# One MoE block: X normalised in place with the router logits out of the attention product, and the last layer norm's inverse roots as powers on GpSimd

## The diff under test

The front is rewritten. X is overwritten with its normalised values, and the later stages multiply by scales kept per token (x_std, x_eps, u_rstd) where the old value is needed. The gate weights are multiplied into the mixer, so that the logits come out of 16 more products with the turned X behind the attention product; the turning of u and its copies go. The staging buffer has two sides of 8 tiles; the raw weights have three slots in place of two. Of the 48 fills four go with each batch's mixer, so 16 come before the last attention product and 32 behind it (before: 12 a batch). The loops over the batches are written out. In the end stage the inverse root, which was a logarithm and an exponential on ScalarE, is a power on GpSimd, and the last sum multiplies X by x_std.

```diff
 # VectorE
+            def norm_of(b):
+                dve.wait_ge(x_rstd_ready, b + 1)
+                for j in range(TB):
+                    n = b * TB + j
+                    dve.tensor_scalar(tile_x(b, j), tile_x(b, j), x_mean[:, n:n + 1], x_rstd[:, n:n + 1],
+                                      ALU.subtract, ALU.mult).then_inc(xn_ready, 1)
...
+            def routes_added(b):
+                dve.wait_ge(routed, b + 1)
+                link(dve.tensor_tensor(logits[:], routes[:, :, E:2 * E], by_tile(att_scale[:, :]), ALU.mult), apart)
+                link(dve.tensor_tensor(logits[:], logits[:], routes[:, :, 0:E], ALU.add), apart)
+                dve.sem_inc(routes_read, 1)
...
+            def low_rows(b, j):
+                n = b * TB + j
+                dve.wait_ge(hi_staged, n + 1)
+                own = stage[:, b % 2, j, 0:D].bitcast(F16)
+                dve.scalar_tensor_tensor(out=own[:, D:2 * D], in0=tile_x(b, j), scalar=u_rstd[:, n:n + 1],
+                                         in1=own[:, 0:D], op0=ALU.mult, op1=ALU.subtract).then_inc(staged, 1)
...
+            def routing(b):
+                attention_added(b)
+                routes_added(b)
+                mark_tokens(b)
+                u_variance(b)
+                choose(b)
+                gates_of(b)
+                mark_gates(b)
...
+            for b in range(B - 1):
+                norm_of(b + 1)
+                routing(b)
+                places_of(b)
+                softmax_max(b + 1)
+                for j in range(3):
+                    low_rows(b, j)
+                softmax_scale(b + 1)
+                for n in range(2):
+                    low_weights(EARLY * (b + 1) + n)
+                for j in range(3, TB):
+                    low_rows(b, j)
+                if b + 2 < B:
+                    norm_stats(b + 2)
+                for n in range(2, EARLY):
+                    low_weights(EARLY * (b + 1) + n)
+            routing(B - 1)
+            low_weights(EARLY * B)
+            low_weights(EARLY * B + 1)
+            places_of(B - 1)
+            low_rows(B - 1, 0)
+            low_rows(B - 1, 1)
+            for j in range(2, TB):
+                low_weights(EARLY * B + j)
+                low_rows(B - 1, j)
+            for n in range(EARLY * B + TB, FILLS):
+                low_weights(n)
...
 # TensorE
+            def mix(b):
+                turn(b, 0) if b else None
...
+                square(halves(5), gram, wks).then_inc(prod_done, 1)
...
+                square(halves(4), wqs, prod).then_inc(scores_done, 1)
...
+                for n in range(2):
+                    turn_weights(EARLY * b + n)
+                pe.wait_ge(probs_ready, b + 1)
+                square(halves(5), probs, wos).then_inc(prod_done, 1)
...
+                square(halves(4), wvT, prod).then_inc(mixer_done, 1)
+                pe.wait_ge(prod_gate_copied, b + 1)
+                square(gate_halves(mixer_gate), wvT, prod_gate, slice(0, E)).then_inc(mixer_gate_done, 1)
+                for n in range(2, EARLY):
+                    turn_weights(EARLY * b + n)
...
             def attend(b):
...
+                for j in range(TB):
+                    for c in range(C):
+                        last = pe.matmul(routes[:, j, :], xnT[:, c, j * P:(j + 1) * P], route[:, c, :],
+                                         start=(c == 0), stop=(c == C - 1))
+                last.then_inc(routed, 1)
...
+            mix(0)
+            for b in range(B - 1):
+                attend(b)
+                gram_of(b + 1)
+                mix(b + 1)
+            attend(B - 1)
+            for n in range(2):
+                turn_weights(EARLY * B + n)
+            ranks_of(B - 1)
+            for n in range(EARLY * B + 2, FILLS):
+                turn_weights(n)
...
 # GpSimd
+            for b in range(B):
+                for j in range(TB):
+                    scatter(b, j)
...
+            def end_power(b, n):
+                of = slice(HALF[n][0], HALF[n][-1] + 1)
+                pool.wait_ge(var_ready, B + 2 * b + n + 1)
+                pool.tensor_tensor(rstd[:, of], end_var[:, of], pow_half[:, of], ALU.pow).then_inc(end_rstd_ready, 1)
+
             for n in range(2):
                 add(0, n)
+            end_power(0, 0)
             with pool.Fori(1, B) as b:
-                for n in range(2):
-                    add(b, n)
+                add(b, 0)
+                end_power(b - 1, 1)
+                add(b, 1)
+                end_power(b, 0)
+            end_power(B - 1, 1)
...
 # ScalarE, end stage
-                power_of_sum(b, n)
                 act.wait_ge(ffn_scale_ready, 2 * b + n + 1)
```

More of the change, by code:

```diff
@@ L75, in moe_block @@
     ROW_MAX = E * REGION
-    POWERS = 3 * B + 1
     CONSTS = 9
+    SLOTS = 3
+    EARLY = 4
+    LOGS = 3 * B + 1
     HALF = [range(TB // 2), range(TB // 2, TB)]
-    FILLS = 3 * (E // B)
-    assert FILLS == 12 and TB == 8 and B % 2 == 0
+    FILLS = 3 * E
+    assert TB == 8 and B >= 2 and EARLY * B + 2 <= FILLS
     x_dram = x.rearrange("b (p j) d -> (b p) (j d)", p=P)
@@ L329, in apart, with slot_of, batch @@
             engine.sem_inc(wait_over, 1)
+        def slot_of(e):
+            return (e + SLOTS - 1) % SLOTS
+        def batch(b):
+            return slice(b * TB, (b + 1) * TB)
         def sends_of(c):
@@ L340, in _, with load_x @@
         def _(sp):
-            for b in range(B):
+            def load_x(b):
                 for n in range(2):
-                    wait(sp, x_loaded[n], 16 * b)
                     half = slice(n * TB // 2 * D, (n + 1) * TB // 2 * D)
                     sp.dma_start(X[:, b * TB * D:(b + 1) * TB * D][:, half],
[L347 to L356, removed]
@@ L359, in _ @@
-            sp.wait_ge(setup_done, 1)
[L361 to L368, removed]
@@ L370, in _, with load_expert @@
-            for r in range(2):
-                load_expert(r, r)
+                                 x_dram[b * P:(b + 1) * P, half]).then_inc(x_loaded[b][n], 16)
+            def load_expert(e):
+                r = slot_of(e)
+                wait(sp, w_low, 3 * (e - SLOTS + 1))
+                w1_e = w1.rearrange("e (r c) h -> (e r) (c h)", c=2)
+                w2_e = w2.rearrange("e d i -> (e d) i")
+                for q in range(C):
+                    at = slice(e * D + q * P, e * D + (q + 1) * P)
+                    sp.dma_start(raw1[:, r, q, :], w1_e[at, :]).then_inc(raw_loaded[r], 16)
+                    sp.dma_start(raw2[:, r, q, :], w2_e[at, :]).then_inc(raw_loaded[r], 16)
@@ new lines, in _ @@
+            load_x(0)
+            for w, to in ((wk, wks), (wq, wqs)):
+                sp.dma_start(to[:], w.rearrange("(c p) f -> p c f", p=P)).then_inc(attn_w_loaded, 16)
+            for w, to in ((wv, wv_raw), (wo, wo_raw)):
+                sp.dma_start(to, w.rearrange("(c p) f -> p c f", p=P)).then_inc(setup_loaded, 16)
+            sp.dma_start(gate_raw, gate_w).then_inc(setup_loaded, 16)
+            sp.dma_start(norm[:], norm_w.rearrange("(c p) -> p c", p=P),
+                         allow_slow_non_contiguous=True).then_inc(setup_loaded, 16)
@@ L373, in _ @@
+            sp.dma_start(gate_b_all[:], gate_b.partition_broadcast(P)).then_inc(setup_loaded, 16)
+            load_x(1)
+            load_expert(0)
+            for b in range(2, B):
+                load_x(b)
+            sp.wait_ge(setup_done, 1)
+            for e in range(1, SLOTS):
+                load_expert(e)
             sp.wait_ge(zeros_ready, 1)
@@ L376, in _ @@
                              zero_rows[:, 0:D].unsqueeze(1).to_broadcast([P, N // P, D])).then_inc(sums_zeroed, 16)
-            with sp.Fori(1, E // 2) as k:
-                for r in range(2):
-                    load_expert(k * 2 + r, r)
+            for e in range(SLOTS, E):
+                load_expert(e)
             sp.wait_ge(w_low, 3 * E)
@@ L396, in _ @@
             sp.wait_ge(pads_written, 16 * (E + 1))
-            for j in range(TB):
-                sp.wait_ge(rows_sent[j], 16 * TOP * B)
+            for side in range(2):
+                for j in range(TB):
+                    sp.wait_ge(rows_sent[side][j], 16 * TOP * len(range(side, B, 2)))
             def load_tile(m, c):
@@ L490, in _, with scatter @@
                       allow_small_or_imprecise_dtypes=True).then_inc(consts, 1)
-            def scatter(b, side, j):
+            def scatter(b, j):
+                side = b % 2
                 pool.wait_ge(staged, TB * b + j + 1)
@@ L498, in scatter @@
                         rows, bass.IndirectOffsetOnAxis(ap=row_i[:, side, j * TOP + k:j * TOP + k + 1], axis=0),
[L499 to L516, removed]
+                        stage[:, side, j, :], None).then_inc(rows_sent[side][j], 16)
+            for b in range(B):
+                for j in range(TB):
+                    scatter(b, j)
             pool.wait_ge(step_biases_done, 1)
@@ L706, in _, with mix @@
-            gram_out(0)
```

(242 more changed lines are left out.)

427 lines of the change are left out of this document (141 added, 286 removed).

## The computation

```python
# x: (4, 1024, 256) f32; Wq, Wk, Wv, Wo: 256 x 256; 16 experts, top 4 of them for each token
def attn(x):                       # channel attention: the scores are 256 x 256
    q, k, v = x @ Wq, x @ Wk, x @ Wv
    p = softmax(swap(q) @ k / sqrt(8))
    return swap(p @ swap(v)) @ Wo
def ffn(x):
    t = x * rsqrt(mean(x * x) + eps) * norm_w
    logits = t @ gate_w.T + gate_b
    gates = softmax over the top 4 logits of a token, 0 elsewhere
    h = t @ w1[e].T + b1[e]; a, b = min(h[::2], 7), clip(h[1::2], -7, 7)
    y = (a * sigmoid(1.702 * a) * (b + 1)) @ w2[e].T + b2[e]
    return x + sum over e of gates[e] * y[e]
x = x + layernorm(attn(layernorm(x)))
x = x + layernorm(ffn(layernorm(x)))
```

## Where the time went without the edit

| what | value |
|---|---|
| time, median of 3 runs (lowest to highest) | 670.41 us (664.11 to 671.84) |
| the profiled execution, its time and its span | 665.03 us, 663.3 us |
| mean granted TensorE clock, as a share of full speed | 0.886 |
| busy share of the span: PE, DVE, ACT, POOL | 79%, 72%, 49%, 62% |
| last chain, by engine | PE 63%, DVE 12%, issue 7%, DMA 6%, POOL 5%, ACT 5% |

### Profiler output for the unedited kernel

How to read it: one execution, slowest core, us unless ns; L and a number is a source line. 1 busy time by engine, 2 the same in 40 slices (tenths; PEclk the granted TensorE clock), 3 DMA queues, 4 the chain that set the end, 5 groups by cost and what they waited for, 6 DMA issues and landing times.

```text
span 663.3 us, 15523 instructions
## 1 busy us (share of the span) xinstructions
PE 526.1 (79%) x3923; PEld 452.9 (68%) x3924; DVE 478.4 (72%) x1265; ACT 323.6 (49%) x710; POOL 412.4 (62%) x337
## 2 busy tenths in 40 slices
PE   0888788778774640099999999999999999982874
PEld 0777667667663520088888888888888888871643
DVE  5236836945945660179999999999999999983685
ACT  1246446447435240034555555555555555555584
POOL 1000065565664677418888888888888788885743
PEclk9999879869866555589999999999999999996898
DMA  6992163463363357549998999989989989922795
GB/s 227 319 366 56 47 203 128 147 202 120 132 212 123 119 202 281 176 84 132 121 122 118 131 135 138 130 123 132 126 123 130 128 121 128 125 32 50 236 289 186
DMA packets 167525, 101.20 MB, mean 153 GB/s; under 512 B 118945, under 2 KB 153137, under 8 KB 167489
## 3 DMA queue, kind: packets, MB, share of 16 engines
q1 hardware_dynamic: 138592, 65.06, 41.8%
q0 software_dynamic: 28896, 35.70, 28.5%
HBM read 26.57 MB, written 57.18 MB: 126 GB/s over the span
## 4 chain that ended last, share of the span: by engine, by line
PE 63%; DVE 12%; issue 7%; DMA 6%; POOL 5%; ACT 5%; SPq 2%; ACTq 0%; DVEq 0%; POOLq 0%
PE bank L1001 31%; PE bank L1014 15%; PE bank L879 5%; POOL expert_rows L497 4%; PE bank L836 3%; DVE W L1229 2%; ACT square_out L652 2%; DMA W<-result_sums 2%; DMA raw<-in_L_ffn_w 2%; PE bank L900 2%; PE bank L939 1%; PE bank L1064 1%; PE bank L845 1%; PE bank L1062 1%; ACT area L567 1%
## 5 line engine op out<-in xcount | busy, mean ns | idle before, releaser
L531 POOL DMA_INDIRECT result_sums<-area,marks x158 | 260.9, 1651 | 71.4 <-issue 41.0
L1001 PE MATMUL bank<-area,W 128*128 128x256 f16 x1896 | 222.2, 275 | 36.0 <-DMA area<-expert_rows 35.9
L1001 PEld LDWEIGHTS bank<-area,W 128*128 x1896 | 186.7, 99 | 59.2 <-issue 36.5
L497 POOL DMA_INDIRECT expert_rows<-stage,row_i x128 | 124.8, 975 | 147.2 <-DVE stage L1217 114.3
L1361 DVE TENSOR_SCALAR area<-bank,bias_ring 128x256 f32<-128x256 f32 x316 | 137.7, 477 | 16.8 <-PE bank L1001 8.4
L1014 PE MATMUL bank<-W,area 128*128 x948 | 116.5, 273 | 1.3 <-ACT area L742 1.3
L1014 PEld LDWEIGHTS bank<-W,area 128*128 128x128 f16 x948 | 92.5, 98 | 12.7 <-issue 2.0
L742 ACT ACTIVATE area<-bank,marks 128x256 f32<-128x256 f32 x158 | 74.0, 472 | 42.9 <-PE bank L1014 41.8
L567 ACT ACTIVATE area<-area 128x512 f16<-128x512 f32 x79 | 49.8, 630 | 73.3 <-DVE area L1381 73.3
L732 ACT ACTIVATE area<-area 128x512 f32<-128x512 f32 x79 | 49.8, 630 | 60.1 <-DVE area L1361 59.3
L939 PE MATMUL bank<-ident,raw 128*128 128x128 f32 x192 | 40.0, 365 | 26.7 <-DVE W L1229 17.7
(11 more groups left out here) (158 smaller groups left out, 577.7 us busy)
## 6 DMA issues: line engine op xcount, KB each, us to landing
raw<-in_L_ffn_w SPq DMA_DIRECT2D x32, 256.0 KB, 3.3
result_sums<-zero_rows SPq DMA_DIRECT2D x2, 4096.0 KB, 21.4
W<-result_sums SPq DMA_DIRECT2D x32, 256.0 KB, 5.0
expert_rows<-zero_rows SPq DMA_DIRECT2D x17, 288.0 KB, 2.8
X<-in_L_attn_x SPq DMA_DIRECT2D x8, 512.0 KB, 5.1
raw<-in_L_ffn_w SPq DMA_DIRECT2D x32, 128.0 KB, 3.5
out<-W SPq DMA_DIRECT2D x8, 512.0 KB, 3.6
result_sums<-area,marks POOLq DMA_INDIRECT x158
```

Of the source, the lines that this page charges most:

```text
L497: pool.indirect_dma_start(rows, bass.IndirectOffsetOnAxis(ap=row_i[:, side, j * TOP + k:j * TOP + k + 1], axis=0), stage[:, j, :], None).t ...
L531: pool.indirect_dma_start(sums[c % 2], bass.IndirectOffsetOnAxis(ap=marks[:, c, h, 0:1].bitcast(U32), axis=0), y_t[:, c % RESULTS, h, :], ...
L1001: last = pe.matmul(to, of, uT2[:, c % DATA, 2 * u_part + h, :], start=(n == 1), stop=(n == 3 * C))
```

## Expected

The prediction took the 278 us front, a serial loop with no engine full, as what the change acts on. First tile at about 263 us, 15 us sooner, expert steps unchanged and end stage at nothing gave 655 us, range 637 to 670.

## On the chip

Change in run time: -4.4%.

The changed kernel takes 632.75 us (median of 4 runs, 630.85 to 633.75); the kernel before took 667.26 us (median of 4, 659.6 to 671.84). The ratio is 0.9557, with a 95% interval of 0.9487 to 0.9627; it is taken over fast runs alone, and two of the four runs of the kernel before, 670.41 and 671.84 us, lie over 1.5% above its fastest, so that its fast runs average 661.9 us and the two medians are further apart than the ratio says. The profiled execution's span fell from 663.3 to 631.7 us, by 31.6 us.

A forecast was written before the change was run, and what follows sets the result against it.

The forecast's parts named there:

- 41 us a batch: Serial loop over batches ahead of the first tile load: each step was to fall from 50.4 us to 41 us.
- The rest of the front: Behind the last attention product: late fills ending at 225 to 235 us, then zero rows, first tile at about 263 us.
- a fill there: Weight fill behind the last attention product: some 1.3 us each, about 26 us more for 32 fills instead of about 12.
- the zero rows: Blocks written after the last fill: 29 us, deciding the first tile load, since scatters would end near 230 us.
- The last attention product: End of the loop over batches: it was to start at about 162 us, 30 us sooner.
- the expert steps: Stage after the first tile load: some 325 us with TensorE full, left as they are.
- the end stage: After the expert steps: the power saves half a microsecond per half but waits behind GpSimd's sums; counted as nothing.
- The other side: Front: loop stays at 48 us a batch, set by its chain; time 677 us; no chance of its own given.
- The rival's second half: Behind the loop: the 32 fills push the zero rows behind 250 us; part of the 677 us case.

## Looking back

### Why the direction was right and the size was not

- **Main cause.** The kernel is faster because its first tile is loaded 36.7 us sooner, and that comes from two things that need each other. First, eight of each batch's twelve weight fills left the serial loop over the batches: moved alone, in the old kernel, they shortened each step from 50.4 to 37.0 us, 40 us in three, but the kernel took 667.05 us against 666.47, since the same fills behind the last attention product cost 41 us. Second, the rewritten front, with a third slot for raw weights, made the stretch behind that product short enough to keep the gain: 100.5 us to the first tile load, against 126.3 in the old kernel with its fills moved. With ten of twelve fills left in each batch the new front took 654.83 us; with four, 632.75 us.
- **Where the second part comes from.** The old kernel with its fills moved loads its first tile at 278.29 us, the changed one at 241.16 us. Of these 37.1 us, 13.0 lie between the last product and the first of the 32 fills behind it (34.2 us, now 21.2; the logits come out of the attention product, and the top 4 starts 14.6 us behind its start instead of 28.4). Another 13.6 lie in the fills themselves (57.2 us, now 43.6). The three steps give 6.9 and the start 4.3; the stretch from the last fill to the first tile takes back 0.8. The third slot's part is shown by a run: with two slots in the changed kernel the fills took 54.8 us, 11.2 more, and the kernel 643.76 us. The 13.0 us are read from the two traces; no run took the logits' part back alone.
- **The step that failed: 41 us a batch.** The prediction let a step of the loop fall by 9 us, from 50.4 to 41, for eight fills, the wait for raw weights and the turning of u; it measured 34.7. That is 19 us over three steps. It gives no working for the 41. The fills, with the wait for raw weights among them, were alone worth 13.4 us a step, which is more than the whole estimate, and more than eight times the 1.3 us that the prediction put on a fill elsewhere; the rest of the change took off another 2.3 us. The order of the new front was not in the estimate at all: the gates and ranks of this batch are now done while TensorE does the next batch's gram matrix and scores. With the next batch's softmax put ahead of the choice, and the gates and ranks behind the mixer, the step was 41.1 us and the kernel took 651.19 us; that this is the forecast's 41 us is a coincidence.
- **The rest of the front was sized well.** From the last product to the end of the last fill the prediction had 63 to 73 us; it is 64.8. It put a fill there at 1.3 us; 32 took 43.6 us, 1.36 each. It had the zero rows at 29 us and deciding over the scatters; they take 28.17 us, from 207 to 235 us, while the last scatter starts at 224.75 us. The last attention product was to start 30 us sooner, and started 51.6 us sooner. (Three steps of 41 us make that 28 us, not 30; the first product, which the forecast left at 41.08 us, came 4.5 us sooner as well.) Carried through, that is the whole error at the first tile, which was forecast at 263 us and loaded at 241.16.
- **That the total is off by the same 22 us is in part luck.** The forecast of 655 us started from 670.41 us, while the execution before whose trace it used took 665.03 us; and the expert steps and the end stage became 1.5 and 3.5 us longer, which it had at nothing. These two differences, about 5 us each, cancel.
- **The other side did not happen.** The forecast's rival was a step of 48 us, set by the chain and not by the fills, with the zero rows pushed back by the 32 fills behind the loop. With the fills moved alone the old loop's step was 37.0 us, so the fills set it. The rival's second half is what happened in that run: the last attention product started 40 us sooner, and the zero rows still 4 us later, at 244.97 us instead of 241.08.
- **The end stage** was counted as nothing; it is 3.5 us longer, in the profiled executions. The power on GpSimd took 1.0 to 1.2 us, and the logarithm and exponential of ScalarE 0.5 us before and 0.4 us when put back. With the root back on ScalarE the stage was still 56.5 us, so the power explains about 1 us, and the other 2.5 are not settled: two kernels with the old end stage already differ by 1.8 us (54.0 and 55.8).

### What to carry to other kernels

Work that is moved out of a serial loop gives nothing if it lands on the chain behind the loop (here 40 us saved and 41 us lost); look first at what the tail costs, and shorten the tail as well. Here a third load slot did that, shown by a run, and a shorter way to the logits, read from the traces. In a loop over batches, order the in-order engines so that the longest dependent chain of this batch and the next batch's matrix work run side by side: nearly the same instructions in another order cost 6.4 us a step. When a stage's chain crosses several engines, follow one step of it from row to row before putting a number on it: a step put at 41 us without a working missed here by 6.3 us, 19 us over the loop, against a gain of 36.7 us.

### What the runs showed of the hardware

Granted clock: in the old loop it was 0.83 of full speed in two steps where PE was busy 41 of 51 us, and 0.95 to 1.00 in the new one, where PE was busy 31 of 35 us. In the 32 fills behind the last attention product of the changed kernel (161.9 to 205.5 us), where PE waits between short groups of transposes and was busy 33 of 44 us, it was 0.50, and in the kernel before 0.50 from 230 to 260 us. That is the lower of its two levels, 1.2 GHz, and eight transposes (two fills) that took 1.04 us at full speed took 1.94 us there.

A power of 128x4 numbers on GpSimd took 1.0 to 1.2 us, more than its sum of 128x256 numbers (0.75 us on average), by the profile's spans, which are rough on GpSimd.

In the 32 fills behind the last product two load slots left TensorE of the changed kernel waiting 11.5 us for weights, in a stretch of 55 us in which scatters ran on GpSimd's queue; with the third it was 0.3 us in 44 us. The Trainium skill, in "Trainium Kernel Development and Optimization", section "Best Practices", says to double-buffer so that transfers overlap with compute; here two buffers were not enough, and the measurement decides.
